# Last batch of a fused graph block: tile 7's tail in one VectorE step, transposes in the hop banks, three score units on ScalarE and GpSimd

## The chip, the cores and the metric

The kernel runs on one core of a Trainium2 chip. The metric is the time of one launch on the device, in microseconds (us). TensorE (matmuls, transposes), VectorE, ScalarE and GpSimd run their own instruction queues in order and meet at semaphores; SP (SyncE) issues nearly all DMAs.

## What is computed

Eight independent batches; each has a node matrix x (1024 x 256) and an adjacency matrix A (1024 x 1024):

```python
# layer 0: attention-weighted graph filter of order 3, with residual and layer norm
Xw = X @ Wv + bv
e = leaky_relu(sj[:, None, :] + si[:, :, None] + ab[0])      # sj, si: Xw @ the halves of aw
T = A * exp(e); T = T / (T.sum(-1) + 1e-12)
H = X @ Wk[0] + bk[0] + T @ X @ Wk[1] + bk[1] + T @ T @ X @ Wk[2] + bk[2]
x1 = layernorm(x + relu(H))
# layer 1: one weight per node, softmax over the nodes
q, k = split(x1 @ W_qk.T);  v = x1 @ W_v.T
w = sum_m( (q_n . k_m) / 8 * A[n, m] )
out = layernorm(x1 + softmax_n(w) * v)
```

## The kernel before

Rows are cut into 8 tiles of 128 nodes, columns of A into two halves of 512. Operands of the matmuls are kept as a high and a low part (`a_hi`, `a_lo`, `q_hi`, `q_lo`, ...); a product is three matmuls (`mm3`), a score two. The eight batches run as a software pipeline of slots: slot s does the front of batch s (loads, exponentials, the first products), the back of batch s-1 (two hops over A, layer norm, q, k, scores, v) and the tail of batch s-2 (softmax, second layer norm). Slots 0, 1 and the last two are written out, the rest are a loop. Slot 8 has only a back and a tail (`front` is false), slot 9 only a tail. Each engine's order within a slot is written out by hand in its own `slot` function.

The change touches the back of the last batch, in slot 8. There, after the second hop (`hop2_tile`, tiles 0 to 7 alternately in PSUM banks `hop[0]` and `hop[1]`), per tile: VectorE finishes h in `xw` (line 933), ScalarE applies ReLU (650), GpSimd adds the residual into `xn` (486), VectorE takes statistics (`x1_stats`, 878). For pairs of tiles `pair_moments` (842 to 847) and GpSimd's power and shift (`pair_scale`, 422 and 424) give the scale, and `normalise_x1` (769) or ScalarE (578) makes x1. x1 is transposed in four pairs of tiles (`x1_transpose`, 1128), in `gen[0]`, `gen[1]`, `gen[0]`, `gen[1]`; each pair is copied as the high part by ScalarE (`x1t_hi_copy`, 585), and VectorE makes the low part (`x1t_lo_part`, 776).

`qk_half` h makes q and k of half h in bank `misc`; ScalarE copies q, k and a duplicate of q (594, 595, 597), VectorE makes their low parts (783, 786). `v_tile` j makes 128 rows of v in a gen bank, ScalarE copies them to `v_sb` (603). A score unit u (0 to 15) is half u // 8 of the columns and tile u % 8 of the rows: two matmuls (1193, 1194) into bank u % 4 of `score` (the two `si_b` and the two `hop` banks), then one VectorE step that multiplies by the adjacency unit in `stage` (8 buffers) and sums the row into `w_part` (794). Score u + 4 waits until unit u has left its bank. When all 16 are done, `w_col` (989) and `w_max` (991) lead to slot 9: TensorE transposes `w_max` (1214), then maximum, exponential, total (1218), the scaled rows (`last_rows`), the statistics and the stores.

SP loads `stage` units 8 to 15 when VectorE has used units 0 to 7 (`load_adj_s`, 311).

Order on TensorE in slot 8, after hop tile 7: `qk_half` 0, v 0 to 2, transposes 2, score 0, transposes 3, scores 1 to 3, `qk_half` 1, v 3 to 5, scores 4 and 5, v 6, scores 6 and 7, v 7, scores 8 to 15.

Of the kernel before, what the change touches and what calls it, by code (L numbers as in the profile page):

```python
# [18 lines left out]
def bass_gnn_pair(nc, xT, x, adj, adjT, vecs, Wv0T, Wk2, Wk10, bk, WqkT, WvT, out):  # L19
# [32 lines left out]
    with ExitStack() as ctx:  # L52
# [81 lines left out]
        def x1t_bank(front, i):  # L134
            return hop[i % 2] if front else gen[i % 2]
# [7 lines left out]

        LO_AT_HOP2 = ((), (), (), (), (0, 1), (2,), (3,), (4,))
# [22 lines left out]
        y2_pool = sem("y2_pool")  # L167

# [78 lines left out]

        def has_prior(batch):

            return not isinstance(batch, int) or batch > 0  # L250
# [29 lines left out]
        def _(sp):  # L280
# [42 lines left out]
            def slot(s, front, back, tail):  # L323
# [49 lines left out]
                if back:  # L373
                    for v in range(SR, SU):
                        load_adj_s(g, front, v)
# [7 lines left out]
        def _(pool):  # L383
# [34 lines left out]
            def pair_scale(g, i):  # L418
# [3 lines left out]
                TT(rstd[:, pair], var_e[:, pair], neg_half[:, 0:2], ALU.pow).then_inc(rstd_done, 1)  # L422
                pool.wait_ge(rstd_done, nth(g, 2, i))
# [24 lines left out]
            def slot(s, front, back, tail):  # L448
# [31 lines left out]
                for it in range(NT):  # L480
                    if back:
# [3 lines left out]
                        pool.wait_ge(relu_done, nth(g, NT, it + 1))  # L485
                        TT(xn[:, it, :], xw[:, it, D:2 * D], xn[:, it, :], ALU.add).then_inc(res_done, 1)  # L486
# [9 lines left out]
                elif front:  # L496
# [18 lines left out]
        def _(act):  # L515
# [72 lines left out]
            def qk_hi_copy(g, front, h):  # L588
# [5 lines left out]
                nc.scalar.copy(q_hi[0:E, cols], b[0:E, :]).then_inc(qk_hi_done, 1)  # L594
                nc.scalar.copy(k_cat[0:E, cols], b[E:2 * E, :]).then_inc(qk_hi_done, 1)
                act.wait_ge(qk_hi_done, nth(g, 2 * NH, 2 * h + 1))
                nc.scalar.copy(q_hi[E:2 * E, cols], q_hi[0:E, cols].bitcast(F32)).then_inc(q_dup_done, 1)

            def v_copy(g, front, tail, j):
# [3 lines left out]
                nc.scalar.copy(v_sb[:, j, :], v_bank(front, j)[:, 0:D]).then_inc(v_copied, 1)  # L603

            def slot(s, front, back, tail):
# [42 lines left out]
                for it in range(NT):  # L648
# [43 lines left out]
                for j in range(0 if front else TPH, NT):  # L692
                    if front and j < 4:
# [6 lines left out]
        def _(dve):  # L700
# [63 lines left out]
            def normalise_x1(g, front, n):  # L764
                if n == TPH:
                    dve.wait_ge(shift_done, nth(g, 2, 2))
                elif n == NT - 2:
                    dve.wait_ge(shift_done, nth(g, 2, 2 if front else 3))
# [10 lines left out]
            def qk_lo_part(g, front, h):  # L779
# [4 lines left out]
                                ALU.subtract).then_inc(qk_lo_done, 1)  # L784
                dve.wait_ge(qk_hi_done, nth(g, 2 * NH, 2 * h + 2))
                V.tensor_tensor(k_cat[E:2 * E, cols], b[E:2 * E, :], k_cat[0:E, cols].bitcast(F32),
                                ALU.subtract).then_inc(qk_lo_done, 1)

            def score_unit(g, u):
# [4 lines left out]
                V.scalar_tensor_tensor(stage[:, u % SR, :], score[u % 4][:, :], 1.0, stage[:, u % SR, :],  # L794
                                       ALU.mult, ALU.mult, accum_out=w_part[:, it, h:h + 1])\
# [23 lines left out]
            def last_rows(t):  # L819

                for n in range(TPH, NT):
# [16 lines left out]
            def pair_moments(g, i):  # L838
# [8 lines left out]
                V.tensor_tensor(var_e[:, pair], mv[:, pair, 1], var_e[:, pair], ALU.add).then_inc(var_done, 1)  # L847

# [31 lines left out]
            def slot(s, front, back, tail):  # L880
# [40 lines left out]
                for it in range(NT):  # L921
                    if back:
# [3 lines left out]
                        if not front and it == NT - 1:  # L926
# [8 lines left out]
                        if it:  # L935
# [21 lines left out]
                x1_stats(g, NT - 1)  # L957
                if front:
# [365 lines left out]
```

## Time and profile before

| | |
|---|---|
| time, median of 3 runs (lowest to highest) | 678.93 us (678.67 to 679.37) |
| the profiled execution: time, its span | 679.86 us, 678.1 us |
| mean granted TensorE clock | 0.991 |
| busy, share of the span: TensorE, its weight load | 97%, 92% |
| VectorE, ScalarE, GpSimd | 65%, 51%, 58% |
| instructions | 14796 |
| read from, written to HBM | 85.72 MB, 8.39 MB |

Times in the rows are us from the span's start. A row in order of time gives start, length, engine, line, operation, output and inputs, and a count when several like instructions are merged; a bracket at its end tells how long the engine had been idle before it and what released it. A row without a bracket followed other work at once. A matmul's length includes its way through the array, so matmuls overlap: their pace is the distance of their starts. PE is TensorE, DVE VectorE, ACT ScalarE, POOL GpSimd.

### The profile page before, as it was taken

How to read it: one execution, taken by the hardware profiler on the slowest of the kernel's cores; microseconds unless marked ns; L12 is line 12 of the kernel's file. 1: busy time of each engine (PE TensorE's matmuls, PEld its weight loads, DVE VectorE, ACT ScalarE, POOL GpSimd, SP SyncE). 2: the span in 40 equal slices, each digit the busy share in tenths (PEclk: the TensorE clock that was granted, in tenths of full speed). 3: DMA queues.
4: the chain of work that ended last, by engine and by line, in shares of the span. 5: the costliest groups of instructions: out<-in, count | busy, mean ns of one | idle time of the engine just before them, and what ended most of it. 6: DMA issues, size and time to landing. Idle time of an engine off the chain costs nothing.

```text
span 678.1 us, 14796 instructions
## 1 busy us (share of the span) xinstructions
PE 660.4 (97%) x4820; PEld 626.1 (92%) x4820; DVE 441.3 (65%) x1354; ACT 343.2 (51%) x816; POOL 390.3 (58%) x443
## 2 busy tenths in 40 slices
PE   8999999999999999999999999999999999999991
PEld 8899989999899988999899998999989999899980
DVE  4736765767647677477665676666765767646476
ACT  5924583346734376263852638425583346713343
POOL 4895678417863288534875257832678417834303
PEclk9999999999999999999999999999999999999996
DMA  8528217253262613526153361625517244322332
GB/s 309 173 89 286 62 43 251 89 172 132 95 217 77 231 63 124 186 77 233 61 170 139 108 237 50 199 95 161 202 41 258 86 158 138 93 93 88 101 115 72
DMA packets 59434, 94.46 MB, mean 139 GB/s; under 512 B 5392, under 2 KB 21904, under 8 KB 59408
## 3 DMA queue, kind: packets, MB, share of 16 engines
q1 hardware_dynamic: 58992, 93.87, 41.7%
q8 instruction: 14, 0.23, 0.1%
q10 hardware_dynamic: 416, 0.27, 0.1%
q14 instruction: 12, 0.10, 0.0%
HBM read 85.72 MB, written 8.39 MB: 139 GB/s over the span
## 4 chain that ended last, share of the span: by engine, by line
PE 95%; ACT 2%; DVE 1%; DMA 1%; issue 1%; POOL 0%; SPq 0%; DVEq 0%; POOLq 0%
PE hop L1001 9%; PE hop L1003 9%; PE hop L1002 9%; PE hop L1080 9%; PE hop L1079 9%; PE hop L1081 8%; PE gen L1001 8%; PE gen L1003 8%; PE gen L1002 7%; PE misc L1001 2%; PE misc L1003 2%; PE misc L1002 2%; PE si_b L1193 2%; PE si_b L1194 2%; PE hop L1193 2%; PE hop L1194 2%
## 5 line engine op out<-in xcount | busy, mean ns | idle before, releaser
L398 POOL TENSOR_TENSOR a_lo<-m_unit,a_hi 128x512 fp32r<-128x512 f32 x128 | 164.0, 1297 | 32.0 <-ACT a_hi L546 20.8
L1001 PE MATMUL hop<-z_cat,a_hi 128*128 128x256 f32 x512 | 144.8, 283 | 0.0
L1003 PE MATMUL hop<-z_cat,a_lo 128*128 128x256 f32 x512 | 144.1, 281 | 0.0
L1002 PE MATMUL hop<-z_cat,a_hi 128*128 128x256 f32 x512 | 144.0, 281 | 0.0
L1080 PE MATMUL hop<-y_cat,a_hi 128*128 128x258 f32 x480 | 136.0, 283 | 0.0
L1079 PE MATMUL hop<-y_cat,a_hi 128*128 128x258 f32 x480 | 135.8, 283 | 0.0
L1081 PE MATMUL hop<-y_cat,a_lo 128*128 128x258 f32 x480 | 134.3, 280 | 0.0
L486 POOL TENSOR_TENSOR xn<-xw,xn 128x256 f32<-128x256 f32 x64 | 47.3, 739 | 95.0 <-ACT xw L650 95.0
L1001 PEld LDWEIGHTS hop<-z_cat,a_hi 128*128 128x128 f32 x512 | 96.4, 188 | 0.0
L1002 PEld LDWEIGHTS hop<-z_cat,a_hi 128*128 128x128 f32 x512 | 96.4, 188 | 0.0
L1003 PEld LDWEIGHTS hop<-z_cat,a_lo 128*128 128x128 f32 x512 | 96.4, 188 | 0.0
L1081 PEld LDWEIGHTS hop<-y_cat,a_lo 128*128 128x128 f32 x480 | 91.4, 190 | 0.0
L761 DVE SCALAR_TENSOR_TENSOR m_unit<-si_b,factor,m_unit 128x512 f32<-128x512 f32 x128 | 89.6, 739 | 2.4 <-DMA m_unit<-adjT_dram 2.4
L1080 PEld LDWEIGHTS hop<-y_cat,a_hi 128*128 128x128 f32 x480 | 90.6, 189 | 0.0
L1079 PEld LDWEIGHTS hop<-y_cat,a_hi 128*128 128x128 f32 x480 | 90.2, 188 | 0.0
L466 POOL TENSOR_TENSOR z_cat<-xw,z_cat 128x256 fp32r<-128x256 f32 x64 | 46.7, 739 | 73.6 <-ACT z_cat L620 72.6
L620 ACT CAST z_cat<-xw 128x256 fp32r<-128x256 f32 x64 | 25.9, 408 | 116.7 <-DVE xw L864 116.7
L650 ACT ACTIVATE xw<-xw 128x256 f32<-128x256 f32 x64 | 26.7, 417 | 114.3 <-DVE xw L933 114.3
L546 ACT CAST a_hi<-m_unit 128x512 fp32r<-128x512 f32 x128 | 79.5, 634 | 1.3 <-DVE m_unit L761 1.1
L1001 PE MATMUL gen<-w_hi,xt_hi 128*128 128x512 f32 (+1 forms) x208 | 73.7, 354 | 0.2 <-POOL xt_lo L456 0.2
L1003 PE MATMUL gen<-w_hi,xt_lo 128*128 128x512 f32 (+1 forms) x208 | 71.6, 344 | 0.0
L1002 PE MATMUL gen<-w_lo,xt_hi 128*128 128x512 f32 (+1 forms) x208 | 71.5, 344 | 0.0
(185 smaller groups left out, 1480.2 us busy)
## 6 DMA issues: line engine op xcount, KB each, us to landing
m_unit<-adjT_dram SPq DMA_DIRECT2D x128, 256.0 KB, 4.9
stage<-adj_dram SPq DMA_DIRECT2D x128, 256.0 KB, 4.3
stage<-xT_dram SPq DMA_DIRECT2D x32, 256.0 KB, 3.8
xn<-x_dram SPq DMA_DIRECT2D x16, 512.0 KB, 4.6
out_dram<-v_sb SPq DMA_DIRECT2D x14, 512.0 KB, 3.3
out_dram<-v_sb SPq DMA_DIRECT2D x3, 256.0 KB, 2.1
xw<-Wk_dram SPq DMA_DIRECT2D x1, 512.0 KB, 6.3
xn<-bk_dram SPq DMA_DIRECT2D x1, 384.0 KB, 8.3
```

What stands on the lines that cost most here:

```text
L398: TT(a_lo[:, jt, cols], m_unit[:, u % MR, :], a_hi[:, jt, cols].bitcast(F32), ALU.subtract)\
L466: TT(z_cat[:, it, D:2 * D], xw[:, it, 0:D], z_cat[:, it, 0:D].bitcast(F32), ALU.subtract)\
L486: TT(xn[:, it, :], xw[:, it, D:2 * D], xn[:, it, :], ALU.add).then_inc(res_done, 1)
L546: nc.scalar.copy(a_hi[:, jt, h * HALF:(h + 1) * HALF], m_unit[:, u % MR, :]).then_inc(a_hi_act, 1)
L761: V.scalar_tensor_tensor(m_unit[:, u % MR, :], si_b[h][:, :], factor[:, jt, 0:1], m_unit[:, u % MR, :], ALU.max, ALU.mult).then_inc(m_done, 1)
L1001: mm(o, l_hi, r_hi, start=first, stop=False)
L1002: mm(o, l_hi, r_lo, start=False, stop=False)
L1003: return mm(o, l_lo, r_hi, start=False, stop=last)
L1079: mm(o[:, 0:YL], a_hi[:, jt, rows], y_cat[:, jt, 0:YL], start=(jt == 0), stop=False)
L1080: mm(o[:, 0:YL], a_hi[:, jt, rows], y_cat[:, jt, YL:2 * YL], start=False, stop=False)
L1081: last = mm(o[:, 0:YL], a_lo[:, jt, rows], y_cat[:, jt, 0:YL], start=False, stop=(jt == NT - 1))
L1193: mm(score[u % 4][:, :], q_hi[:, rows], k_cat[:, cols], start=True, stop=False)
```

## The change

All of it is in the back of the last batch; the slots in the loop stay as they are.

- Tile 7: ReLU and residual in one VectorE step (`drain_row`), no ScalarE and GpSimd step; the mean is subtracted in normalising (`drain_normalise`), so no shift is computed for tiles 6 and 7. Statistics of tile 6 stand in front of h of tile 7.
- x1's pairs 2 and 3 are transposed in `hop[0]` and `hop[1]`; pair 2 follows `qk_half` 0 at once, pair 3 follows v 2.
- ScalarE copies q, then x1's pair 2, k, q's duplicate; for half 1 q, the duplicate, k. VectorE makes k's low part after normalising.
- Units 4, 7, 10: ScalarE copies the score to `xw`, GpSimd multiplies by the adjacency, ScalarE sums the row. VectorE takes the other 13 and then waits for the three sums.
- Adjacency units 8 to 15 are loaded into `m_unit`, without waiting for `stage`.
- TensorE: scores 0 to 2, `qk_half` 1, score 3, v 3 and 4, scores 4 to 15, v 5 and 6; v 7 behind the transpose of `w_max`. v 5 to 7 are no longer copied to `v_sb`; `last_rows` reads them from their banks, as before.

```diff
         def x1t_bank(front, i):
-            return hop[i % 2] if front else gen[i % 2]
+            return hop[i % 2] if front or i >= 2 else gen[i % 2]
+        DRAIN_ACT = (4, 7, 10)
+        DRAIN_DVE = tuple(u for u in range(SU) if u not in DRAIN_ACT)
+        def drain_adj(u):
+            return stage[:, u, :] if u < SR else m_unit[:, u - SR, :]
...
+            def load_adj_last(g, v):
+                sp.wait_ge(a_lo_done, nth(g, UNITS, UNITS))
+                sp.dma_start(m_unit[:, v - SR, :],
+                             adj[g].rearrange("(n p) j -> p n j", p=P)[:, v - NT, HALF:2 * HALF])\
+                    .then_inc(s_adja[v - SR], 16)
...
+                if i == 3:
+                    return
                 pool.wait_ge(rstd_done, nth(g, 2, i))
                 TT(shift[:, pair], n_mean[:, pair], rstd[:, pair], ALU.mult).then_inc(shift_done, 1)
...
+                if back and not front:
+                    for k, u in enumerate(DRAIN_ACT):
+                        pool.wait_ge(drain_copied, k + 1)
+                        wait_drain_adj(pool, g, u)
+                        TT(xw[:, k, :], xw[:, k, :], drain_adj(u), ALU.mult).then_inc(drain_times, 1)
...
+            def drain_copy(g, k):
+                u = DRAIN_ACT[k]
+                act.wait_ge(s_done, nth(g, SU, u + 1))
+                nc.scalar.copy(xw[:, k, :], score[u % 4][:, :]).then_inc(drain_copied, 1)
+            def drain_sum(k):
+                h, it = divmod(DRAIN_ACT[k], NT)
+                act.wait_ge(drain_times, k + 1)
+                nc.scalar.activation(xw[:, k, :], xw[:, k, :], ACT.Identity, accum_out=w_part[:, it, h:h + 1])\
+                    .then_inc(drain_summed, 1)
...
-                    qk_hi_copy(g, front, 0)
-                    for j in range(3):
-                        v_copy(g, front, tail, j)
+                    q_hi_copy(g, front, 0)
                     x1t_hi_copy(g, front, 2)
+                    k_hi_copy(g, front, 0)
+                    q_dup_copy(g, 0)
+                    v_copy(g, front, tail, 0)
                     x1t_hi_copy(g, front, 3)
-                    qk_hi_copy(g, front, 1)
+                    v_copy(g, front, tail, 1)
+                    v_copy(g, front, tail, 2)
+                    q_hi_copy(g, front, 1)
+                    q_dup_copy(g, 1)
+                    k_hi_copy(g, front, 1)
                     v_copy(g, front, tail, 3)
+                    v_copy(g, front, tail, 4)
+                    drain_copy(g, 0)
+                    drain_copy(g, 1)
+                    drain_sum(0)
+                    drain_copy(g, 2)
+                    drain_sum(1)
+                    drain_sum(2)
+                    return
...
+            def drain_row(g):
+                dve.wait_ge(h_done, nth(g, NT, NT))
+                dve.wait_ge(s_xn[1], nth(g, 16, 16))
+                V.scalar_tensor_tensor(xn[:, NT - 1, :], xw[:, NT - 1, D:2 * D], 0.0, xn[:, NT - 1, :],
+                                       ALU.max, ALU.add).then_inc(drain_res, 1)
+                dve.wait_ge(drain_res, 1)
+                V.bn_stats(stats[:, NT - 1, :], xn[:, NT - 1, :]).then_inc(stats_done, 1)
+                dve.wait_ge(stats_done, nth(g, NT, NT))
+                for n in (NT - 2, NT - 1):
+                    V.bn_aggr(mv[:, n, :], stats[:, n, :]).then_inc(aggr_done, 1)
+                dve.wait_ge(aggr_done, nth(g, NT, NT))
+                V.tensor_scalar(var_e[:, NT - 2:NT], mv[:, NT - 2:NT, 1], EPS, None, ALU.add).then_inc(var_done, 1)
+            def drain_normalise(g):
+                dve.wait_ge(rstd_done, nth(g, 2, 3))
+                for n in (NT - 2, NT - 1):
+                    V.tensor_scalar(xn[:, n, :], xn[:, n, :], mv[:, n, 0:1], rstd[:, n:n + 1],
+                                    ALU.subtract, ALU.mult).then_inc(x1_dve, 1)
...
                             normalise_x1(g, front, 5)
+                            x1_stats(g, NT - 2)
                         dve.wait_ge(hop_done, nth(g, 2 * NT, NT + it + 1))
...
-                    pair_moments(g, 3)
-                    qk_lo_part(g, front, 0)
-                    normalise_x1(g, front, 6)
-                    normalise_x1(g, front, 7)
+                    drain_row(g)
+                    q_lo_part(g, front, 0)
+                    drain_normalise(g)
+                    k_lo_part(g, front, 0)
                     x1t_lo_part(g, front, 2)
-                    score_unit(g, 0)
                     x1t_lo_part(g, front, 3)
-                    for u in range(1, TPH):
-                        score_unit(g, u)
-                    qk_lo_part(g, front, 1)
-                    for u in range(TPH, SU):
-                        score_unit(g, u)
+                    for u in range(3):
+                        drain_unit(g, u)
+                    q_lo_part(g, front, 1)
+                    drain_unit(g, 3)
+                    k_lo_part(g, front, 1)
+                    for u in DRAIN_DVE[TPH:]:
+                        drain_unit(g, u)
+                    dve.wait_ge(drain_summed, len(DRAIN_ACT))
...
+                elif u >= 4 and not front and u - 4 in DRAIN_ACT:
+                    pe.wait_ge(drain_copied, DRAIN_ACT.index(u - 4) + 1)
+                elif u >= 4 and not front:
+                    pe.wait_ge(w_part_done, nth(g, SU, DRAIN_DVE.index(u - 4) + 1))
...
                     qk_half(g, front, 0)
+                    x1_transpose(g, front, 2)
                     for j in range(3):
                         v_tile(g, front, j)
-                    x1_transpose(g, front, 2)
-                    score_unit(g, front, 0)
                     x1_transpose(g, front, 3)
-                    for u in range(1, TPH):
+                    for u in range(3):
                         score_unit(g, front, u)
                     qk_half(g, front, 1)
+                    score_unit(g, front, 3)
                     v_tile(g, front, 3)
                     v_tile(g, front, 4)
+                    for u in range(TPH, SU):
+                        score_unit(g, front, u)
                     v_tile(g, front, 5)
-                    score_unit(g, front, 4)
-                    score_unit(g, front, 5)
                     v_tile(g, front, 6)
...
```

## Rows read from the trace of the kernel before

**Rows 1.** Busy time in one stretch: span, length, each engine's us (count), clock, DMA.

```profile
659.00:664.50 5.50, 3.63 (x16) 2.35 (x14) 5.15 (x17) 0.21 (x1) 0.00 (x0) 1.00 0.40 127
```

**Rows 2.** VectorE in order of time, last batch.

```profile
644.44 0.48 DVE L933 SCALAR_TENSOR_TENSOR xw<-hop,rinv,xw 128x256 f32<-128x256 f32 x1
...
646.22 0.43 DVE L878 BATCH_NORM_STATS2 stats<-xn 128x6 f32<-128x256 f32 x1 [0.96 <-POOL xn L486]
...
648.55 0.74 DVE L769 TENSOR_SCALAR xn<-xn,rstd,shift 128x256 f32<-128x256 f32 x2
...
650.28 0.68 DVE L794 SCALAR_TENSOR_TENSOR stage<-si_b,stage 128x512 f32<-128x512 f32 x1
...
650.89 0.69 DVE L776 TENSOR_TENSOR xt_lo<-gen,xt_hi 128x512 fp32r<-128x512 f32 x1
...
656.03 0.69 DVE L794 SCALAR_TENSOR_TENSOR stage<-si_b,stage 128x512 f32<-128x512 f32 x1 [0.69 <-PE si_b L1194]
...
663.59 0.69 DVE L794 SCALAR_TENSOR_TENSOR stage<-hop,stage 128x512 f32<-128x512 f32 x1
...
664.32 0.17 DVE L989 TENSOR_REDUCE w_col<-w_part 128x8 f32<-128x16 f32 x1
```

**Rows 3.** TensorE in order of time, same stretch.

```profile
644.23 0.40 PE L1001 MATMUL misc<-xt_hi,wqk_hi 128*128 128x512 f32 x1
...
645.60 0.28 PE L1001 MATMUL gen<-wv_hi,xt_hi 128*128 128x256 f32 x1
...
648.36 0.66 PE L1128 MATMUL gen<-ident,xn 128*128 128x128 f32 x4 [0.44 <-ACT v_sb L603]
...
649.43 0.63 PE L1128 MATMUL gen<-ident,xn 128*128 128x128 f32 x4
...
651.63 0.50 PE L1001 MATMUL misc<-xt_hi,wqk_hi 128*128 128x512 f32 x1 [0.17 <-DVE xt_lo L776]
...
653.12 0.28 PE L1001 MATMUL gen<-wv_hi,xt_hi 128*128 128x256 f32 x1
...
655.29 0.47 PE L1193 MATMUL si_b<-k_cat,q_hi 128*128 128x512 f32 x1
655.60 0.39 PE L1194 MATMUL si_b<-k_cat,q_lo 128*128 128x512 f32 x1
...
664.74 0.32 PE L1214 MATMUL misc<-ident,w_max 128*128 128x128 f32 x1 [2.11 <-DVE w_max L991]
666.06 0.38 PE L1218 MATMUL misc<-e_sum,ones 128*128 128x1 f32 x2 [1.00 <-ACT e_col L623]
```

**Rows 4.** ScalarE in order of time, same stretch.

```profile
645.80 0.58 ACT L594 CAST q_hi<-misc 64x512 fp32r<-64x512 f32 x1 [0.43 <-PE misc L1003]
...
650.10 0.59 ACT L585 CAST xt_hi<-gen 128x512 fp32r<-128x512 f32 x1 [0.46 <-PE gen L1128]
...
655.17 0.92 ACT L603 COPY v_sb<-gen 128x256 f32<-128x256 f32 x3
...
665.82 0.19 ACT L623 ACTIVATION_READ_ACCUMULATOR e_col<-w_col,n_max 128x1 f32 x1
```

**Rows 5.** GpSimd in order of time, same stretch.

```profile
647.28 0.71 POOL L422 TENSOR_TENSOR rstd<-var_e,neg_half 128x2 f32<-128x2 f32 x1 [1.09 <-DVE var_e L847]
```

**Rows 6.** Two lines: minimum/median/maximum ns, first and last start (GpSimd, VectorE).

```profile
L398 POOL TENSOR_TENSOR a_lo<-m_unit,a_hi x128: 1270/1296/1348, 19.2 to 595.8; 128x512 fp32r<-128x512 f32 x128
...
L794 DVE SCALAR_TENSOR_TENSOR stage<-si_b,stage x64: 680/690/695, 94.0 to 662.4; 128x512 f32<-128x512 f32 x64
```

**Rows 7.** Busy time, as in rows 1: score units 3 to 15, batch before the last.

```profile
587.80:597.10 9.30, 9.30 (x59) 8.27 (x58) 8.03 (x27) 3.96 (x10) 9.26 (x11) 1.00 0.77 254
```

**Rows 8.** SP's DMA queue in order of time, up to 640 us.

```profile
626.11 3.17 SPq L311 DMA_DIRECT2D stage<-adj_dram  x4
```

**Rows 9.** VectorE in order of time, n_mean of pair 2.

```profile
641.82 0.64 DVE L846 TENSOR_SCALAR n_mean<-mv 128x2 f32<-128x2 f32 x1
```

**Rows 10.** Busy time by stretch, as in rows 1, after the total.

```profile
666.50:667.50 1.00, 0.00 (x0) 0.00 (x0) 0.93 (x4) 0.55 (x2) 0.00 (x0) 0.50 0.00 0
```

More of the change, by code:

```diff
@@ L246, in nth, with wait_drain_adj @@
             return batch * per_batch + c
+        def drain_adj(u):
+            return stage[:, u, :] if u < SR else m_unit[:, u - SR, :]
+        def wait_drain_adj(eng, g, u):
+            if u < SR:
+                eng.wait_ge(s_adjs[u], nth(g, 16 * (SU // SR), 16))
+            else:
+                eng.wait_ge(s_adja[u - SR], nth(g + 1, 16, 16))
         def has_prior(batch):
@@ L374, in slot @@
                     for v in range(SR, SU):
-                        load_adj_s(g, front, v)
+                        if front:
+                            load_adj_s(g, front, v)
+                        else:
+                            load_adj_last(g, v)
             run_slots(sp, slot)
@@ L484, in slot @@
                             pool.wait_ge(s_xn[it // TPH], nth(g, 16, 16))
-                        pool.wait_ge(relu_done, nth(g, NT, it + 1))
-                        TT(xn[:, it, :], xw[:, it, D:2 * D], xn[:, it, :], ALU.add).then_inc(res_done, 1)
+                        if front or it < NT - 1:
+                            pool.wait_ge(relu_done, nth(g, NT, it + 1))
+                            TT(xn[:, it, :], xw[:, it, D:2 * D], xn[:, it, :], ALU.add).then_inc(res_done, 1)
                     if back and it == 4:
@@ L646, in slot @@
                     return
-                for it in range(NT):
+                for it in range(NT if front else NT - 1):
                     act.wait_ge(h_done, nth(g, NT, it + 1))
@@ L684, in slot @@
                 else:
-                    qk_hi_copy(g, front, 0)
-                    for j in range(3):
-                        v_copy(g, front, tail, j)
+                    q_hi_copy(g, front, 0)
                     x1t_hi_copy(g, front, 2)
+                    k_hi_copy(g, front, 0)
+                    q_dup_copy(g, 0)
+                    v_copy(g, front, tail, 0)
                     x1t_hi_copy(g, front, 3)
-                    qk_hi_copy(g, front, 1)
-                    v_copy(g, front, tail, 3)
-                for j in range(0 if front else TPH, NT):
-                    if front and j < 4:
+                    v_copy(g, front, tail, 1)
[3 more added lines that the diff above has]
+                    k_hi_copy(g, front, 1)
+                    v_copy(g, front, tail, 3)
+                    v_copy(g, front, tail, 4)
[6 more added lines that the diff above has]
+                    return
+                for j in range(NT):
+                    if j < 4:
                         a_hi_unit(f, g, back, 12 + j)
@@ L787, in qk_lo_part @@
                                 ALU.subtract).then_inc(qk_lo_done, 1)
+            def qk_lo_part(g, front, h):
+                q_lo_part(g, front, h)
+                k_lo_part(g, front, h)
             def score_unit(g, u):
@@ L934, in slot @@
                                                xw[:, it, D:2 * D], ALU.mult, ALU.add).then_inc(h_done, 1)
-                        if it:
+                        if it and (front or it < NT - 1):
                             x1_stats(g, it - 1)
@@ L956, in slot @@
                     x1t_lo_part(g, front, 0)
[L957 removed]
                 if front:
+                    x1_stats(g, NT - 1)
                     dve.wait_ge(stats_done, nth(g, NT, NT))
```

52 lines of the change are left out of this document (33 added, 19 removed).

## The prediction

> **What bounds the kernel now.** Over the whole run TensorE is the bound, as the busy shares in the table above show. But the change alters the code of the last batch only, and there the bound changes from link to link, so I read that stretch: first the busy time by stretch, then the order of time on each engine, and in it the starts of those instructions whose idle time has a releaser. The reader is to see this chain, backwards from the end.
>
> From 659.0 to 664.5 us VectorE is busy 5.15 of 5.50 us, ScalarE 0.21 and GpSimd 0.00 [rows 1]: VectorE alone multiplies scores by adjacency. It starts a unit each 0.61 us (650.28 to 650.89), and takes the twelve units 4 to 15 from 656.03 to 663.59, after which the row sums `w_col` start at 664.32 [rows 2]. Score 4, which opens this row of units, starts on TensorE at 655.29, so score 4 to `w_col` is 9.03 us. TensorE is not early or late by itself: from 651.63 (second half of q and k) to 653.12 and on through v tiles 3 to 5 to 655.29 it has no idle time [rows 3]. So that piece is 3.66 us of TensorE work. The q and k half at 651.63 was waited for: VectorE's low part of x1's pair 3, at 650.89, released it; that part stood behind a score unit (650.28) and ScalarE's copy of pair 3 at 650.10, which waited for the transposes at 649.43 [rows 2 to 4]. Those in turn came after pair 2's transposes at 648.36, held for 0.44 us by ScalarE's copies of v (they leave the gen banks), and after the normalising of tiles 6 and 7 at 648.55 [rows 2, 3]. That one hangs on tile 7: h at 644.44, ReLU on ScalarE, residual on GpSimd (0.96 us of idle VectorE), statistics at 646.22, the power on GpSimd at 647.28 [rows 2, 5]. Behind `w_col` comes one serial chain to the end of the span, 13.78 us, which the change leaves alone but for v tile 7.
>
> **The change part by part.** The sum is made against the profiled run (679.86 us, span 678.1), 0.93 above the median 678.93; I subtract the same from both.
>
> *Tile 7 and x1's pair 3.* Removed are ReLU on ScalarE and the residual on GpSimd, with the two changes of engine; added is one VectorE step of h's shape (0.48). `x1_stats(6)` moves in front of h of tile 7: the row of h at 644.44 shows no idle time in front of it [rows 2], so this costs between 0 and one statistics step (0.43); I take 0.2. h then starts at 644.64, the fused step at 645.16, statistics at 645.68 against 646.22: 0.54 earlier [rows 2]. From statistics to the power was 1.06 (646.22 to 647.28); one small operation fewer only helps, I count 1.06. Power at 646.74, 0.71 long, done at 647.45 [rows 5]. Normalising follows at 647.5, no longer behind k's low part, and its 0.74 end at 648.24. TensorE: qk half 0 runs from 644.23 to 645.60 (1.37). Pair 2's transposes now go to a hop bank that tile 6 has left, so they wait for nothing and take about 0.45; v tiles 0 to 2 take 2.17, like the three tiles from 653.12 to 655.29; TensorE is free at 648.22 [rows 3]. Both say 648.3 for pair 3's transposes against 649.43. ScalarE must also be ready: four copies of about 0.6 from 645.80 and one v copy (three take 0.92) end at 648.6, before the transposes are out at 648.3 + 0.67 = 648.97 (0.67 is 649.43 to 650.10) [rows 3, 4]. Copy 0.59, then VectorE's low part 0.69, now with no unit in front of it: 650.27, and TensorE at 650.32 against 651.63. **Gain 1.31.**
>
> *q and k half 1 to score 4.* 1.37 for the half without a gap before it, score 3 is moved in between (two matmuls of the half's shape, which come each 1.37 / 6 = 0.23: 0.46), then two v tiles of 0.72 where three stood: 3.27 against 3.66 [rows 3]. **Gain 0.39.** Copying q, its duplicate and then k on ScalarE (each about 0.6, from about 651.9) gives q's duplicate at 653.1, before score 4 at 653.59; k's copy is wanted for score 8 only.
>
> *Score 4 to `w_col`.* Call score 4's start t. Scores follow each 0.46, and one is out 0.62 after its start (0.23 and the second matmul's 0.39 [rows 3]). Units 4, 7 and 10 go elsewhere. VectorE takes unit 5 at t + 1.12, 6 at 1.73, 8 when its score is out at 2.50, 9 at 3.11, 11 at 3.88 (score again), then 12 to 15 each 0.61 later: 6.32. In before `w_col` came 0.73 after the last unit's start [rows 2]; so t + 7.05 against 9.03. **Gain 1.98.** VectorE alone with no wait for scores would give 0.3 more, which is the lower bound of the time.
>
> *The three units elsewhere* are priced at nothing because ScalarE and GpSimd stand idle there. Not shown before is a multiplication of this shape on GpSimd and an Identity with a row sum on ScalarE. Bounds: GpSimd subtracts this shape in 1.27 to 1.35 [rows 6]; as far end I keep twice its median, 2.6, and take 1.30, the row of the same shape and operand count. ScalarE's copy of this shape takes 0.59, an accumulator read 0.19 [rows 4]; I take 0.6 for a copy and 0.83 for a sum, whose input is in SBUF and not in PSUM (far end twice the copy, 1.2). Chain: copy 4 out at 655.0, product 656.4, sum 657.2, copy 10 at 657.8, product 7 at 657.7, product 10 at 659.2, last sum 660.0; VectorE's last unit ends at 660.6. Cover 0.6, gone at 1.5 for a product; then VectorE's new wait for three sums, behind which `w_col` and everything after it queue, is released by ScalarE. Behind GpSimd's and ScalarE's new waits stands nothing else that is due before the softmax. TensorE's scores 8, 11 and 14 wait for the copies of 4, 7 and 10 to have their banks: wanted at 655.4, 656.8 and 658.2, there at 655.0, 656.2 and 657.8.
>
> Here the Trainium skill speaks against the change: "GPSIMD Engine Reference", section 4.1, says to keep elementwise multiplying on VectorE, GpSimd being about twice as slow. Here that is so (1.30 against 0.69 [rows 6]). By that rule the three units were better left on VectorE, and the last step's gain would be not 1.98 but 0.15 (677.1); by the row of busy time [rows 1] two idle engines are free, and I follow the row.
>
> *v tiles 5 to 7 last.* 5 and 6 (1.44) stand behind score 15, on TensorE from about 659.1 to 660.5; `w_max`'s transpose comes at 664.74 - 3.68 = 661.06. Tile 7 stands between that transpose and the total's matmul, 1.32 us apart (664.74, 666.06) [rows 3], and needs 0.72 and 0.28 of drain. Both free; tile 7 with a slow start would cost up to 0.15. VectorE's last rows read these banks only after the total.
>
> *Loads.* SP puts units 8 to 15 into `m_unit` as soon as the last a_lo is done, which starts at 595.8 for the last time [rows 6], so the eight follow the four issued from 626.11 at 0.79 each: issued by 635.6, wanted at 656 [rows 8]. Before, they waited for VectorE's units. Behind them on SP stand only the output stores of the end. Free, and no gain.
>
> Sum: 1.31 + 0.39 + 1.98 = 3.68. Span 674.4, profiled run 676.2, median 678.93 - 3.68 = **675.2 us**.
>
> **The rivals.**
>
> *A: the front gain falls away.* Pair 3 depends on three things that arrive within 0.4 us: TensorE 648.22, normalising 648.24, ScalarE 648.6. If h, the power or a ScalarE copy queues 1.3 longer, qk half 1 starts where it did and 0.39 + 1.98 = 2.37 is left: 676.6. For it: tiny steps on VectorE do get stuck, `n_mean` took 0.64 while GpSimd worked on the residual [rows 9]. Against: that residual is gone for tile 7, and GpSimd has only the power then.
>
> *B: the ScalarE and GpSimd chain ends last.* Decides from 1.5 us a product. At 2.0 the chain ends at 655.1 + 6.0 + 0.83 = 661.9 in place of 660.6: gain 2.4, 676.5. At the far end, 2.6, it ends at 663.7: 678.3. Against: 128 subtractions between 1.27 and 1.35 [rows 6].
>
> *C, the other side: the products hold VectorE.* If a GpSimd product and a VectorE unit exclude one another, three products add 3 × 1.30 = 3.9 to VectorE's row, and with the last sum (0.83) behind them 4.7: 679.1 to 680.0, slower than before; beyond 0.2% only if the sums and the copies also hold up scores. It decides from a hold of 1.23 a product. For it: the 0.64 of `n_mean` [rows 9]. Against: VectorE's 64 units of the `si_b` banks over all batches take 0.68 to 0.70 without exception, and a_lo at most 1.35 [rows 6], though a row of units has GpSimd busy beside it, 9.26 of 9.30 us in the batch before the last [rows 7].
>
> The Trainium skill, "SBUF — State Buffer", section "Who interferes with whom", says that the two lock each other out where VectorE has two SBUF inputs or a two-port mode. A drain unit has one SBUF input, its score being in PSUM, so by the rule C fails; by its letter the fused step of tile 7 could be held, but GpSimd rests then. The steady rows agree.
>
> TensorE's clock is no rival of weight: 0.50, the 1.2 GHz level, is granted from 666.5 on [rows 10], after the lone steps of TensorE at 664.74 and 666.06 [rows 3]; through all the drain's gaps before it was not, and the change makes these shorter.
>
> **How the numbers follow.** The likeliest, 675.2, has 0.78; A 0.12 (676.6), B 0.05 (676.5, of it 0.02 at the far end, within 0.2%), C 0.05 (0.03 within 0.2%, 0.02 beyond). 0.2% is 1.36 us, about what a measurement of this kernel can tell from no change; so faster 0.78 + 0.12 + 0.03 = 0.93, the same 0.05, slower 0.02. The range goes from 3.68 + 0.3 of gain less the runs' own 0.3, 674.6, to A's 676.6, which takes in the unknown costs (0.23 more for tile 6's statistics, 0.15 for tile 7, 0.2 for TensorE's first matmuls after a wait) and the runs' 0.4.
>
> **What would show it.** Right: pair 2's transposes with no wait, near 645.6; pair 3's near 648.3; qk half 1 near 650.3; score 4 near 653.6; `w_col` near 660.6, released by VectorE's own unit; products of 1.3 us on GpSimd; units of 0.69 beside them. Wrong: `w_col` released by ScalarE's sums (B), units longer than 0.7 beside a product (C), normalising later than 648.5 (A), a matmul of the total held by v tile 7.

## The result

| | before | changed |
|---|---|---|
| median (lowest to highest), 6 runs each | 679.07 us (678.67 to 679.68) | 675.56 us (675.13 to 676.25) |
| ratio, 95% interval | | 0.9945 (0.9935 to 0.9955) |
| profiled execution: time, span | 679.86 us, 678.1 us | 675.35 us, 673.5 us |

The gain is 3.5 us; 3.68 was forecast, 675.2 us against 675.56.

The spans of the two profiled executions differ by 4.6 us, more than the medians. The work up to q and k of the first half (qk half 0) is the same in both, yet that half starts at 644.23 before [rows 3] and at 643.29 now; these 0.94 us are there since the first 17 us of the run (last section). So I measure the changed stretch from that start to `w_col`: 644.23 to 664.32 is 20.09 us before, 643.29 to 659.79 is 16.50 now, a gain of 3.59. All experiments below are measured by this interval, called the drain. From `w_col` to the end of the span it is 13.78 before and 13.71 now.

TensorE of the changed kernel in order of time (columns as in [rows 3]):

```profile
643.29 0.39 PE L1111 MATMUL misc<-xt_hi,wqk_hi 128*128 128x512 f32 x1
...
644.65 0.60 PE L1238 MATMUL hop<-ident,xn 128*128 128x128 f32 x4
...
647.26 0.63 PE L1238 MATMUL hop<-ident,xn 128*128 128x128 f32 x4
647.94 0.47 PE L1302 MATMUL si_b<-k_cat,q_hi 128*128 128x512 f32 x1
...
649.41 0.39 PE L1111 MATMUL misc<-xt_hi,wqk_hi 128*128 128x512 f32 x1
...
652.70 0.39 PE L1302 MATMUL si_b<-k_cat,q_hi 128*128 128x512 f32 x1
...
658.17 0.28 PE L1111 MATMUL gen<-wv_hi,xt_hi 128*128 128x256 f32 x1
...
660.21 0.32 PE L1324 MATMUL misc<-ident,w_max 128*128 128x128 f32 x1 [0.45 <-DVE w_max L1101]
660.29 0.36 PE L1111 MATMUL gen<-wv_hi,xt_hi 128*128 128x256 f32 x1
...
661.53 0.38 PE L1330 MATMUL misc<-e_sum,ones 128*128 128x1 f32 x2 [0.28 <-ACT e_col L680]
```

Pair 2's transposes follow qk half 0 at once (644.65). Pair 3's begin 3.97 us after qk half 0 (647.26), 5.20 before. qk half 1 begins at 6.12 (649.41), 7.40 before. Score 4 is at 652.70. From pair 3's transposes to v tiles 5 and 6 (658.17) no row of TensorE has idle time. That alone does not make TensorE the bound: score 0 (647.94) starts 0.68 us after pair 3's transposes and 0.11 after the end of VectorE's low part of k (next rows), and where that low part is done earlier, in the experiment with k's low part before normalising, the 0.68 are 0.38. v tile 7 fits between the transpose of `w_max` and the total, which waits for ScalarE 0.28 us all the same.

VectorE in order of time:

```profile
643.70 0.46 DVE L1041 SCALAR_TENSOR_TENSOR xw<-hop,rinv,xw 128x256 f32<-128x256 f32 x1
644.20 0.42 DVE L940 SCALAR_TENSOR_TENSOR xn<-xw,xn 128x256 f32<-128x256 f32 x1
644.65 0.43 DVE L943 BATCH_NORM_STATS2 stats<-xn 128x6 f32<-128x256 f32 x1
...
646.38 0.73 DVE L953 TENSOR_SCALAR xn<-xn,mv,rstd 128x256 f32<-128x256 f32 x2 [0.23 <-POOL rstd L449]
647.14 0.69 DVE L858 TENSOR_TENSOR k_cat<-misc,k_cat 64x512 fp32r<-64x512 f32 x1
647.87 1.37 DVE L844 TENSOR_TENSOR xt_lo<-hop,xt_hi 128x512 fp32r<-128x512 f32 x2
...
653.82 0.69 DVE L879 SCALAR_TENSOR_TENSOR stage<-si_b,stage 128x512 f32<-128x512 f32 x1 [0.20 <-PE si_b L1303]
...
659.00 0.68 DVE L879 SCALAR_TENSOR_TENSOR m_unit<-hop,m_unit 128x512 f32<-128x512 f32 x1
...
659.79 0.17 DVE L1099 TENSOR_REDUCE w_col<-w_part 128x8 f32<-128x16 f32 x1
```

Tile 7's statistics follow h and the fused step with no GpSimd between (644.65; before they waited 0.96 [rows 2]); normalising is at 646.38, no longer behind k's low part, which now follows it (647.14). The low parts of x1's pairs 2 and 3 (647.87, two merged) are done at 649.24, 0.17 before qk half 1. The first of the later units waits 0.20 us for its score; the last starts at 659.00, and `w_col` comes at 659.79, without a wait.

ScalarE, the copy of unit 4, the first sum and the last:

```profile
653.39 0.61 ACT L654 COPY xw<-si_b 128x512 f32<-128x512 f32 x1
...
655.41 0.63 ACT L659 ACTIVATE xw<-xw 128x512 f32<-128x512 f32 x1
...
658.09 0.63 ACT L659 ACTIVATE xw<-xw 128x512 f32<-128x512 f32 x1 [0.64 <-POOL xw L536]
658.63 0.19 ACT L659 ACTIVATION_READ_ACCUMULATOR xw<-xw 128x1 f32 x1
```

GpSimd's three products, two merged in the first row:

```profile
654.07 2.63 POOL L536 TENSOR_TENSOR xw<-xw,stage 128x512 f32<-128x512 f32 x2 [7.73 <-ACT xw L654]
656.76 1.30 POOL L536 TENSOR_TENSOR xw<-xw,m_unit 128x512 f32<-128x512 f32 x1
```

A product takes 1.30, a sum 0.63 and 0.19 for the accumulator read, 0.73 from start to end. The last sum ends at 658.82, the last unit of VectorE at 659.69.

SP's queue (rows of the DMA issue):

```profile
625.19 2.34 SPq L328 DMA_DIRECT2D stage<-adj_dram  x4
627.57 4.95 SPq L335 DMA_DIRECT2D m_unit<-adj_dram  x8
```

Units 8 to 15 follow the first four at 0.62 each, long before they are used.

The chain that ended last, in order of time (start, length, what), where it passes from TensorE to VectorE:

```profile
656.28 0.24 PE hop L1303
656.52 0.02 issue
656.55 0.04 DVE m_unit L879
```

The chain runs through scores on TensorE until 656.5 and from there through VectorE's units. Both are filled to about the same point.

### The profile page after: what moved, and what is told of

It is laid out like the page before. It is cut to its first block, busy times and chain, and to the rows that moved or that the text cites. A ratio compares the mean times of both kernels' runs of the same rounds, so it can differ in the third digit from the quotient of the medians.

```text
span 673.5 us, 14798 instructions
## 1 busy us (share of the span) xinstructions
PE 658.9 (98%) x4820; PEld 625.9 (93%) x4820; DVE 439.9 (65%) x1347; ACT 345.1 (51%) x821; POOL 392.6 (58%) x444
## 4 chain that ended last, share of the span: by engine, by line
PE 96%; ACT 1%; DVE 1%; DMA 0%; issue 0%; POOL 0%; DVEq 0%
PE hop L1111 9%; PE hop L1113 9%; PE hop L1112 9%; PE hop L1190 9%; PE hop L1189 9%; PE hop L1191 8%; PE gen L1111 8%; PE gen L1113 8%; PE gen L1112 7%; PE misc L1113 2%; PE si_b L1302 2%; PE misc L1111 2%; PE misc L1112 2%; PE hop L1302 2%; PE si_b L1303 2%; PE hop L1303 2%
```

## The experiments

All start from the changed kernel. The drain is from one profiled execution of each kernel (start of qk half 0 to start of `w_col`), and in it the step from score 4 to `w_col`. The time is the median. The ratio is to the kernel before; measured again beside the experiments, that kernel took 679.29 to 679.46 us.

| kernel | drain: from, to, us | more than changed | score 4 to `w_col` | time, us | ratio (95% interval) |
|---|---|---|---|---|---|
| before | 644.23, 664.32: 20.09 | 3.59 | 9.03 | 679.07 | 1 |
| changed | 643.29, 659.79: 16.50 | | 7.09 | 675.56 | 0.9945 (0.9935 to 0.9955) |
| changed, run again | 643.71, 660.19: 16.48 | -0.02 | 7.10 | 675.55 | 0.9944 (0.9930 to 0.9957) |
| all units on VectorE | 643.51, 661.33: 17.82 | 1.32 | 8.42 | 677.08 | 0.9961 (0.9949 to 0.9974) |
| v tiles between scores | 643.21, 661.87: 18.66 | 2.16 | 8.56 | 678.18 | 0.9980 (0.9972 to 0.9989) |
| both of these | 643.95, 663.03: 19.08 | 2.58 | 8.96 | 678.61 | 0.9987 (0.9978 to 0.9997) |
| tile 7 by three engines | 643.98, 661.31: 17.33 | 0.83 | 7.10 | 676.71 | 0.9955 (0.9944 to 0.9967) |
| k's low part before normalising | 643.20, 660.60: 17.40 | 0.90 | 7.10 | 676.49 | 0.9956 (0.9942 to 0.9970) |
| loads wait for `stage` | 642.91, 661.81: 18.90 | 2.40 | 9.49 | 678.22 | 0.9983 (0.9972 to 0.9993) |
| a fourth unit elsewhere | 645.38, 662.29: 16.91 | 0.41 | 7.51 | 675.98 | 0.9948 (0.9931 to 0.9964) |
| products doubled | 643.95, 663.04: 19.09 | 2.59 | 9.71 | 678.37 | 0.9988 (0.9978 to 0.9997) |
| v 4 behind the scores | 643.61, 659.91: 16.30 | -0.20 | 7.22 | 675.64 | 0.9944 (0.9931 to 0.9958) |

The medians follow the drain to within about half a microsecond. The intervals of the five kernels with drains of up to 17.82 overlap the changed kernel's; what is said of these rests on the drain. The changed kernel was run again as the comparison for v 4:

> The changed kernel again, for comparison with the run with v tile 4 moved. All theories: interval 16.5, 675.6.

**All units on VectorE.**

```diff
-        DRAIN_ACT = (4, 7, 10)
+        DRAIN_ACT = ()
...
-                    drain_copy(g, 0)
-                    drain_copy(g, 1)
-                    drain_sum(0)
-                    drain_copy(g, 2)
-                    drain_sum(1)
-                    drain_sum(2)
...
-                    dve.wait_ge(drain_summed, len(DRAIN_ACT))
```

> The changed kernel with units 4, 7 and 10 back on VectorE; all else stays. In the changed kernel qk half 0 starts at 643.29 and w_col at 659.79, 16.50 apart (20.09 before). Theory (the third gain of 1.98 is two things, fewer units on VectorE and v tiles no longer between scores): VectorE can start unit 4 at 653.54, after k's low part, and then needs twelve units at 0.613; unit 15 starts 1.28 later than now. Interval 17.8, time 676.8. Rival 1 (the three units are the whole third gain): interval 18.5, time 677.5. Rival 2 (TensorE, which now has no idle time from 647.3 to 659.5, is the bound and the side units buy nothing): interval 16.5, time 675.6.

VectorE of this kernel, k's low part, unit 4, unit 15 and `w_col`:

```profile
653.14 0.69 DVE L852 TENSOR_TENSOR k_cat<-misc,k_cat 64x512 fp32r<-64x512 f32 x1
653.87 0.69 DVE L873 SCALAR_TENSOR_TENSOR stage<-si_b,stage 128x512 f32<-128x512 f32 x1
...
660.60 0.69 DVE L873 SCALAR_TENSOR_TENSOR m_unit<-hop,m_unit 128x512 f32<-128x512 f32 x1
...
661.33 0.17 DVE L1092 TENSOR_REDUCE w_col<-w_part 128x8 f32<-128x16 f32 x1
```

Unit 4 starts right after k's low part, and twelve units run without a wait to 660.60. The drain is 17.82, the theory's 17.8. The three units are worth 1.32, not the 1.83 of three starts: with unit 4 on VectorE the row of units starts 10.36 after qk half 0 and not 10.53, and it has none of the two holes of some 0.13 in which the changed kernel's units 8 and 11 wait for their scores (starts 0.75 apart in place of 0.61). `w_col` starts 0.73 after the last unit and not 0.79, with no sums to wait for. 1.83 less 0.17, 0.27 and 0.06 is 1.33.

**v tiles 5 to 7 between the scores again.**

```diff
-                        if not back:
-                            v_tile(t, False, NT - 1)
...
                     v_tile(g, front, 4)
-                    for u in range(TPH, SU):
-                        score_unit(g, front, u)
                     v_tile(g, front, 5)
+                    score_unit(g, front, 4)
+                    score_unit(g, front, 5)
                     v_tile(g, front, 6)
+                    score_unit(g, front, 6)
+                    score_unit(g, front, 7)
+                    v_tile(g, front, 7)
+                    for u in range(NT, SU):
+                        score_unit(g, front, u)
```

> The changed kernel with v tiles 5 to 7 back where they stood: 5 before score 4, 6 after score 5, 7 after score 7. Theory (TensorE's order is on the path): score 4 comes 0.72 later and every later v tile delays the scores behind it by 0.72, since scores at 0.46 hardly outrun VectorE's nine units; interval from qk half 0 to w_col 16.5 + 2.1 = 18.6, time 677.7. Rival (VectorE is the bound, TensorE's order is not): interval 16.5 to 16.8, time 675.6 to 675.9.

VectorE, units 5, 6 and 8, and `w_col`:

```profile
654.43 0.69 DVE L879 SCALAR_TENSOR_TENSOR stage<-si_b,stage 128x512 f32<-128x512 f32 x1 [0.91 <-PE si_b L1303]
...
655.61 0.69 DVE L879 SCALAR_TENSOR_TENSOR stage<-hop,stage 128x512 f32<-128x512 f32 x1 [0.48 <-PE hop L1303]
...
657.25 0.69 DVE L879 SCALAR_TENSOR_TENSOR m_unit<-si_b,m_unit 128x512 f32<-128x512 f32 x1 [0.94 <-PE si_b L1303]
...
661.87 0.17 DVE L1099 TENSOR_REDUCE w_col<-w_part 128x8 f32<-128x16 f32 x1
```

VectorE waits for TensorE in front of three units, 0.91, 0.48 and 0.94. The drain is 18.66, forecast 18.6: TensorE's order is on the path.

**Both undone.** The edits of the two kernels above in one:

```diff
-        DRAIN_ACT = (4, 7, 10)
+        DRAIN_ACT = ()
...
-                    for u in range(TPH, SU):
-                        score_unit(g, front, u)
                     v_tile(g, front, 5)
+                    score_unit(g, front, 4)
+                    score_unit(g, front, 5)
...
+                    for u in range(NT, SU):
+                        score_unit(g, front, u)
```

> The changed kernel with both undone: all units on VectorE, and v tiles 5 to 7 between the scores. Alone they cost 1.32 and 2.16 of the interval. Theory (each hides part of the other: with v between scores VectorE waits for scores anyway, and three units less on it are worth only 0.4): interval 16.50 + 2.16 + 0.39 = 19.05. Rival (the costs add): 16.50 + 1.32 + 2.16 = 19.98.

VectorE, units 4, 6 and 8, and `w_col`:

```profile
654.74 0.69 DVE L873 SCALAR_TENSOR_TENSOR stage<-si_b,stage 128x512 f32<-128x512 f32 x1 [0.46 <-PE si_b L1296]
...
656.38 0.69 DVE L873 SCALAR_TENSOR_TENSOR stage<-hop,stage 128x512 f32<-128x512 f32 x1 [0.33 <-PE hop L1296]
...
658.02 0.69 DVE L873 SCALAR_TENSOR_TENSOR m_unit<-si_b,m_unit 128x512 f32<-128x512 f32 x1 [0.33 <-PE si_b L1296]
...
663.03 0.17 DVE L1092 TENSOR_REDUCE w_col<-w_part 128x8 f32<-128x16 f32 x1
```

The drain is 19.08, the theory's 19.05 and not 19.98: the costs don't add. VectorE waits 1.12 us for scores here, and 2.33 us in the kernel with v between scores, which has three units less on it. Between scores with v tiles in them, the three units save 0.42 (19.08 to 18.66) instead of 1.32; with all units on VectorE, moving v saves 1.26 (19.08 to 17.82) instead of 2.16. Much of what one engine is relieved of alone, it spends waiting for the other.

**Tile 7 by three engines.**

```diff
-                for it in range(NT if front else NT - 1):
+                for it in range(NT):
...
-                        if front or it < NT - 1:
-                            pool.wait_ge(relu_done, nth(g, NT, it + 1))
-                            TT(xn[:, it, :], xw[:, it, D:2 * D], xn[:, it, :], ALU.add).then_inc(res_done, 1)
+                        pool.wait_ge(relu_done, nth(g, NT, it + 1))
+                        TT(xn[:, it, :], xw[:, it, D:2 * D], xn[:, it, :], ALU.add).then_inc(res_done, 1)
...
-                dve.wait_ge(h_done, nth(g, NT, NT))
-                dve.wait_ge(s_xn[1], nth(g, 16, 16))
-                V.scalar_tensor_tensor(xn[:, NT - 1, :], xw[:, NT - 1, D:2 * D], 0.0, xn[:, NT - 1, :],
-                                       ALU.max, ALU.add).then_inc(drain_res, 1)
-                dve.wait_ge(drain_res, 1)
+                dve.wait_ge(res_done, nth(g, NT, NT))
```

> The changed kernel with tile 7's ReLU back on ScalarE and its residual on GpSimd, all else kept. Theory: statistics of tile 7 come 0.77 later (0.42 ReLU, 0.74 residual and two changes of engine in place of one step of 0.42), pair 3's transposes 0.67 later (they now start with TensorE's end of v 2, so 0.1 is hidden), and qk half 1, which now stands behind score 2 for 0.17, 0.5 later: interval 17.0, time 676.1. Rival (pair 3 hangs on TensorE's v tiles, tile 7's tail is hidden): interval 16.5, time 675.6.

VectorE, tile 7's statistics and the normalising of tiles 6 and 7:

```profile
646.15 0.43 DVE L938 BATCH_NORM_STATS2 stats<-xn 128x6 f32<-128x256 f32 x1 [1.29 <-POOL xn L515]
...
647.88 0.74 DVE L948 TENSOR_SCALAR xn<-xn,mv,rstd 128x256 f32<-128x256 f32 x2 [0.24 <-POOL rstd L449]
```

The statistics wait 1.29 us for GpSimd. The drain is 17.33: 0.83 lost where 0.5 was expected. The theory's direction held, its cover did not: k's low part and so score 0 follow normalising too, so that the scores in front of qk half 1 shift with it and hide nothing (pair 3's transposes come 0.81 later, qk half 1 as well).

**k's low part before normalising.**

```diff
                     q_lo_part(g, front, 0)
-                    drain_normalise(g)
                     k_lo_part(g, front, 0)
+                    drain_normalise(g)
```

> The changed kernel with VectorE's low part of k ahead of the normalising of tiles 6 and 7, as in the kernel before. Theory (pair 3 hangs on VectorE's order): normalising 0.7 to 0.8 later, pair 3's transposes 0.69 later, qk half 1 0.57 later: interval 17.1, time 676.1. Rival (TensorE's v tiles and scores cover it): interval at most 16.7.

VectorE, k's low part and the same normalising in this kernel:

```profile
646.48 0.69 DVE L858 TENSOR_TENSOR k_cat<-misc,k_cat 64x512 fp32r<-64x512 f32 x1 [0.41 <-ACT k_cat L633]
647.21 0.74 DVE L953 TENSOR_SCALAR xn<-xn,mv,rstd 128x256 f32<-128x256 f32 x2
```

Normalising starts 4.01 us after qk half 0 (643.20 here) in place of 3.09. That is 0.92 later and not the 0.7 to 0.8 expected, as k's low part first waits 0.41 us for ScalarE's copy of k. The drain is 17.40, 0.90 more where 0.6 was expected: almost nothing is covered. Score 0 no longer stands behind k's low part and comes 0.62 later only, but then qk half 1 waits for pair 3's low part. Both this and tile 7's tail delay pair 3, and each costs what it delays.

**Loads wait for `stage` again.** Units 8 to 15 go into `stage`, each when its buffer has been used. The buffers of units 4 and 7 are now read by GpSimd, so the loads of 12 and 15 wait for its products.

```diff
...
-                sp.wait_ge(a_lo_done, nth(g, UNITS, UNITS))
-                sp.dma_start(m_unit[:, v - SR, :],
+                if v - SR in DRAIN_ACT:
+                    sp.wait_ge(drain_times, DRAIN_ACT.index(v - SR) + 1)
+                else:
+                    sp.wait_ge(w_part_done, nth(g, SU, DRAIN_DVE.index(v - SR) + 1))
+                sp.dma_start(stage[:, v - SR, :],
...
```

> The changed kernel with adjacency units 8 to 15 loaded into stage again, each when its buffer is free (units 4 and 7 leave theirs only when GpSimd's product is done). The prediction held the moved loads to be free and without gain. If that is so: interval from qk half 0 to w_col 16.5, time 675.6. Rival (what the drain gained in pace it would have lost to the loads): unit 4's buffer comes free at 655.4, SP's queue holds units 12 to 15 behind that wait, a load lands 2.5 to 4 us after its issue, so unit 12 starts near 658.5 instead of 657.16 and unit 15 near 660.4 to 661: interval 17.9 to 18.6, time 677 to 677.7.

VectorE, units 12, 13 and 14 and `w_col`; then SP's queue:

```profile
657.67 0.69 DVE L879 SCALAR_TENSOR_TENSOR stage<-si_b,stage 128x512 f32<-128x512 f32 x1 [0.80 <-DMA stage<-adj_dram]
...
658.96 0.69 DVE L879 SCALAR_TENSOR_TENSOR stage<-si_b,stage 128x512 f32<-128x512 f32 x1 [0.59 <-DMA stage<-adj_dram]
...
660.37 0.69 DVE L879 SCALAR_TENSOR_TENSOR stage<-hop,stage 128x512 f32<-128x512 f32 x1 [0.71 <-DMA stage<-adj_dram]
...
661.81 0.17 DVE L1099 TENSOR_REDUCE w_col<-w_part 128x8 f32<-128x16 f32 x1
```

```profile
649.49 7.40 SPq L335 DMA_DIRECT2D stage<-adj_dram  x8
```

Three units wait for their DMA, together 2.1 us, and the drain is 18.90, 2.40 more, beyond the rival's 17.9 to 18.6. The prediction's "free, and no gain" doesn't describe what this edit does: without it two thirds of the drain's gain are gone. But the old loads are not the only cause. SP issues in order, and in this trace it stood 2.1 us for GpSimd's product of unit 4 before it could issue unit 12 (at 655.02). So a part of the 2.40 comes from the units that went to GpSimd; no run has the old loads with all units on VectorE.

**A fourth unit elsewhere.**

```diff
-        DRAIN_ACT = (4, 7, 10)
+        DRAIN_ACT = (4, 7, 10, 13)
...
                     drain_sum(1)
+                    drain_copy(g, 3)
                     drain_sum(2)
+                    drain_sum(3)
```

> The changed kernel with a fourth unit, 13, on ScalarE and GpSimd. Theory (the side chain is hidden only while it ends before VectorE; in the changed kernel its last sum ends at 658.8, VectorE's last unit at 659.7): the fourth product runs near 658.1 to 659.4, its sum to 660.15, and w_col is released by ScalarE: interval from qk half 0 to w_col 16.9 (16.50 with three). Rival (VectorE's number of units sets the end): 15.9.

VectorE, its last unit and `w_col`:

```profile
660.61 0.69 DVE L881 SCALAR_TENSOR_TENSOR m_unit<-hop,m_unit 128x512 f32<-128x512 f32 x1
...
662.29 0.17 DVE L1101 TENSOR_REDUCE w_col<-w_part 128x8 f32<-128x16 f32 x1 [0.98 <-ACT xw L659]
```

VectorE is done at 661.30 and waits 0.98 us for ScalarE's last sum. The drain is 16.91 as forecast. Of none, three and four units elsewhere, three gives the shortest drain; the fourth makes GpSimd's row of products the bound, since the last sum waits 0.63 for the last product. Other numbers, and other units than these, were not run.

**Products doubled.**

```diff
+                        TT(xw[:, 3 + k, :], xw[:, k, :], drain_adj(u), ALU.mult)
                         TT(xw[:, k, :], xw[:, k, :], drain_adj(u), ALU.mult).then_inc(drain_times, 1)
```

> The changed kernel with each GpSimd product made twice, the first into rows of xw that nothing reads. Theory (B's mechanism: with 2.6 for a product the chain ends last; no lock between a product and VectorE's units): products end at 656.7, 659.3 and 662.0, the last sum at 662.7; w_col is released by ScalarE, interval 19.5, time 678.5; VectorE's units stay at 0.69. Rival (C, the engines exclude one another): units longer than 0.70 beside products, by up to 1.3 each, and interval beyond 20.

VectorE, two units beside products and `w_col`; then GpSimd's products beside them:

```profile
655.07 0.69 DVE L880 SCALAR_TENSOR_TENSOR stage<-hop,stage 128x512 f32<-128x512 f32 x1
...
655.82 0.69 DVE L880 SCALAR_TENSOR_TENSOR m_unit<-si_b,m_unit 128x512 f32<-128x512 f32 x1
...
663.04 0.17 DVE L1100 TENSOR_REDUCE w_col<-w_part 128x8 f32<-128x16 f32 x1 [2.40 <-ACT xw L660]
```

```profile
655.97 1.30 POOL L537 TENSOR_TENSOR xw<-xw,stage 128x512 f32<-128x512 f32 x1
657.23 1.29 POOL L536 TENSOR_TENSOR xw<-xw,stage 128x512 f32<-128x512 f32 x1
```

`w_col` waits 2.40 us for ScalarE: B's mechanism, at B's far end of 2.6 for a product. The drain is 19.09, a little under the theory's 19.5, as products back to back follow each 1.25. Units stay at 0.69 while GpSimd multiplies from 654.71 to 662.25 without a pause; the last unit ends at 660.63, so the two run side by side for 5.9 us. C is refuted for the units. A second effect stayed hidden: ScalarE's copy of unit 10 stood behind the first sum, and score 14 on TensorE waited 0.50 us for it.

**v 4 behind the scores.**

```diff
...
-                    v_tile(g, front, 4)
                     for u in range(TPH, SU):
                         score_unit(g, front, u)
+                    v_tile(g, front, 4)
```

ScalarE's copy of v 4 goes behind its last sum.

> The changed kernel with v tile 4 moved behind score 15 and its copy behind ScalarE's last sum. TensorE has no idle time between 647.3 and 659.5 in the changed kernel, and v 4 stands in front of score 4. Theory: score 4 comes 0.42 earlier, when q's duplicate is there (652.23), and VectorE, starting unit 5 after k's low part, ends 0.3 to 0.5 earlier: interval from qk half 0 to w_col 16.0 to 16.2, time 0.3 to 0.5 under the changed kernel's of the same call. Rival (VectorE's order alone sets the end): 16.5, the same time.

TensorE, score 4:

```profile
652.69 0.47 PE L1302 MATMUL si_b<-k_cat,q_hi 128*128 128x512 f32 x1 [0.26 <-DVE q_lo L851]
```

Score 4 now waits 0.26 us for q's low part, and unit 5 follows VectorE's k low part without a wait (653.95). The drain is 16.30, 0.2 shorter instead of 0.3 to 0.5: VectorE's order takes over as the bound. From `w_col` to the end of the span it is 13.79 in place of 13.71, as v 4 now stands on TensorE in front of the transpose of `w_max`. The medians (675.64 and 675.55) can't tell the two. It is no better version by time.

## Why the prediction was right

Each link of the sum can be set against its measurement; the distances are between rows of one kernel.

| step | forecast gain | measured |
|---|---|---|
| qk half 0 to qk half 1 | 1.31 | 7.40 - 6.12 = 1.28 |
| qk half 1 to score 4 | 0.39 | 3.66 - 3.29 = 0.37 |
| score 4 to `w_col` | 1.98 | 9.03 - 7.09 = 1.94 |
| sum | 3.68 | 3.59 |

- **Tile 7 and pair 3.** The size was right, and up to pair 3's transposes the mechanism too. The fused step took 0.42 (0.48 was taken), normalising came at 3.09 after qk half 0 (3.27 forecast), and pair 3's transposes 3.97 after it (4.07). They waited for TensorE's v tiles, as the tie of 648.22 and 648.24 had left open. The last release was another: the sum let qk half 1 follow pair 3's low part, but that was done 0.17 before. qk half 1 followed scores 0 to 2, which stand in front of it, and score 0 followed k's low part, which stands behind normalising; the sum had neither. From the end of normalising to qk half 1 that way took 2.30 (647.11 to 649.41). Behind the forecast end of normalising, 648.24, it would have given 650.54, 6.31 after qk half 0, where 6.09 was forecast; that normalising came 0.18 earlier made up for it. So the hit of 6.12 is partly luck.
- **The same link, undone.** Tile 7's tail and VectorE's order carry 0.83 and 0.90 when undone alone. Rival A did not occur. No run undoes the move of pairs 2 and 3 to the hop banks, or ScalarE's new order, so what these alone are worth is not shown.
- **qk half 1 to score 4.** Right; TensorE had no gap.
- **Score 4 to `w_col`.** The starts of units 5, 8, 11 and 15 came where the sum put them, within 0.03 us (1.12, 2.49, 3.85 and 6.30 after score 4). But the sum put the step down to units 4, 7 and 10, 1.83 of its 1.98, and carried v's move only in the spacing of the scores. In this step, undone alone, the three units cost 1.33, v's order 1.47, the old loads 2.40, more together than the 1.94 that it gained. With units and v's order both undone the step is 8.96, 0.07 under before; with v's order alone it is 0.61 under, with the units alone 0.47, with both 1.94. Each gets much of its worth from the other.
- **The three units elsewhere.** Products of 1.30 were right, sums a little shorter than taken (0.73, not 0.83), and the cover is 0.87 and not 0.6. The doubled product and the fourth unit show the bound the prediction named: the side chain ends last when it is longer.
- **Loads.** This is the term that was mis-sized. It was priced as free and without gain. It costs nothing indeed, but the sum should have asked what the old loads would do at the new pace and behind GpSimd's products: 2.40 us.
- **v tiles 5 to 7.** Right: 5 and 6 end before `w_max`, 7 before the total.
- **Products on GpSimd.** With all units on VectorE the last step still gained 0.61 (9.03 to 8.42), where the prediction had 0.15. That the median, 677.08, meets its 677.1 is luck: 677.1 was counted from 678.93, and the kernel before, measured beside this one, took 679.46. GpSimd's product takes 1.30 against VectorE's 0.69, and still the busier engine gains by giving it away. The Trainium skill, "GPSIMD Engine Reference", section 4.1, which keeps elementwise work on VectorE as GpSimd is about twice as slow, is right on the price here; its advice would have cost 1.32 us of drain.
- **Rival C.** Units were not held beside 5.9 us of products. Its evidence, the 0.64 of `n_mean` [rows 9], looks like a hold all the same: the step ends at 642.46 where GpSimd's residual ends at 642.44 (641.53 and 641.52 in the changed kernel), and `n_mean` of pair 3, with GpSimd idle, took 0.17. So products beside other VectorE steps may cost something; beside these units they did not. The Trainium skill, "SBUF — State Buffer", section "Who interferes with whom", spares a VectorE step with at most one SBUF input outside the two-port modes; the units, 0.69 each, agree.
- **TensorE's clock.** It played no part: 1.00, the 2.4 GHz level, was granted from qk half 0 to `w_col` in both profiled executions.

What stays open: how much of the 2.40 the old loads would cost without GpSimd's products, what the transposes' banks are worth alone, and what sets the moment at which TensorE's first matmuls change their pace (last section).

## What to carry to other kernels

At the end of a pipelined kernel, follow the last stretch link by link and set the release of each wait against the next-latest thing; a sum made from such links came within 0.04 us per link here, once because two errors cancelled. When several engines are filled to nearly the same point, the edits that relieve them belong together, and each looks worth less when tried alone (the three units 0.42 in place of 1.32). And when a stretch is made faster, ask of every transfer that is not touched, or moved "for nothing", whether it would still arrive in time.

## What the runs showed besides

The work ahead of the drain is the same in all these kernels, but qk half 0 started between 642.91 us (loads back in `stage`) and 645.38 us (a fourth unit) in their profiled executions. The traces show where this arises: in the first 17 us. The first transposes into the `si_b` banks start at 14.32 us in the one and at 16.99 in the other, and from there to qk half 0 it is 628.4 to 628.6 us in all twelve. Ahead of them TensorE's matmuls of 262 columns follow one another each 0.22 us at first and each 0.12 later, and this pace changes at 8.80 us in the one and at 13.81 in the other. The granted clock reads 1.00 in both stretches; what sets the moment no run here shows. Spans of two executions can so differ by 2.5 us for a reason that has nothing to do with the edit. The drain, taken between two rows of one execution, repeated to 0.02 us for the changed kernel.

GpSimd's products take 1.30 alone and follow one another each 1.25 to 1.26 when queued, so a row of six took 7.5 us and not 7.8.
